# Expert biases mixed on split parts, and two VectorE savings in the routing of a four-stage transformer block

## The chip, the cores and the metric

The kernel runs on one core of a Trainium2 chip. The metric is the device time of one execution in microseconds (us). The core has five engines with instruction queues of their own: TensorE (PE in the profile; its weight loads are PEld), VectorE (DVE), ScalarE (ACT), GpSimd (POOL) and SyncE (SP, which here only issues DMAs). They meet through semaphores.

## The reference

The input is a batch of 8 sequences of 256 tokens with 512 features, so 2048 tokens, which the kernel holds as 16 tiles of 128. Four residual stages follow one another; the change touches the second:

```python
x = x + _L0_attn_ref(_layernorm(x), mask, weight, bias)      # block-sparse linear layer
x = x + _L0_ffn_ref(_layernorm(x), router_weight, router_bias, expert_bias)
x = x + _L1_attn_ref(_layernorm(x), ...)                     # attention on latent keys and values
x = x + _L1_ffn_ref(_layernorm(x), ...)                      # gated feed-forward

# _L0_ffn_ref, with 64 experts and the 8 best of them
logits = flat @ router_weight.T + router_bias
scores = softmax(logits)
topk_w, topk_idx = top_k(scores, 8)
w_sum = topk_w.sum(-1)
w_dense = zeros(T, 64).at[..., topk_idx].add(topk_w)         # 8 of 64 weights kept
bias_mix = w_dense @ expert_bias                             # (T, 64) x (64, 512)
out = flat * w_sum + bias_mix
```

All arithmetic is in float32. The matrix products of the other stages are computed on split operands: a value is rounded to a type that TensorE reads in one pass (F32R, the "hi" part), the remainder is the "lo" part, and three products hi·hi, lo·hi, hi·lo are added up. The product `w_dense @ expert_bias` in the kernel before is one float32 matmul.

## The kernel before, in words

The stage around the change covers about the first tenth of the span. It runs the sparse linear layer (class `SparseLinear`), the routing (`RoutedBias`), and the splitting and first use of the key/value weights together, as a software pipeline written out by hand. One list of steps (`head_steps`) is walked by all five engines: in step s the linear layer works on tiles s-1 to s-4, and the routing, whose own counter is i = s - 5, works on tiles i to i-7, each engine running its part of the linear layer first and its part of the routing after it. Each engine takes its instructions strictly in that order, so an instruction that waits holds up all behind it. The tiles of the routing in one step i are these:

- tile i: ACT applies the layer norm (`h`); tile i-1: PE transposes it (L1054) and ACT copies it to SBUF (`h1t`, L970);
- tile i-2: PE computes the logits (L1046, four matmuls in float32); DVE adds the bias (L998) and later reduces to the negative maximum (L1010);
- tile i-3: ACT takes the exponential (L940); DVE finds the 8 largest (L978), replaces them by zero in a copy (L980), sums and inverts, and subtracts the copy from the exponentials (`r_chosen`, L986): what is left is the 8 chosen weights; POOL combines factors (L923, L926);
- tile i-4: PE transposes `r_chosen` (L1024), ACT scales x (L945) and copies the transposed weights to SBUF (`r_chosen_t`, L950);
- tile i-5: PE multiplies them with the expert biases (L1039; `e_bias` has rows 64 to 127 zeroed); DVE adds the product to x (L991), takes statistics of the new x (L96) and aggregates them (L100); POOL makes the layer norm factors (L104, L108, L110);
- tiles i-6 and i-7: ACT applies the next layer norm, PE transposes (L1032), ACT and DVE write the two parts of the result (`h_hi`, `h_lo`).

The order on PE in one step is: flip of the linear layer (L771), 12 matmuls of it (L823), transpose of `r_chosen` (L1024), transposes for tile i-7 (L1032), expert biases (L1039), logits (L1046), transposes of tile i-1 (L1054), and from step 18 on two tasks of the key/value projection (L1314, L1321). L1024 and L1054 write the same PSUM bank, `ps_t`. Each therefore waits until the last one's content has been read: `await_turn_bank`, whose condition for L1054 is that ACT has copied `r_chosen_t` (`ctc_done`).

POOL has in each step the addition of the linear layer's bias to x (L683), the combination, the layer norm factors of up to three tiles, and from step 9 on one or two pieces of the key/value weights (L73, `kv_w_lo`; each piece waits for its hi part from ACT, and the load of the next but one piece waits until this one is split). At step 7 it zeroes the unused halves of `e_bias` and `r_chosen` (L912, L914).

Of the kernel before, what the change touches and what calls it, by code (L numbers as in the profile page):

```python
# [829 lines left out]
class RouterWeights:  # L830
# [12 lines left out]


class RoutedBias:
# [5 lines left out]
    def __init__(self, sem, sb, bank, x, ident, ln, ln_next, weights, h3, st):  # L851
        self.x, self.ident, self.ln, self.ln_next, self.weights, self.h3 = x, ident, ln, ln_next, weights, h3
        self.h = sb("h1", [P, 2, HID], F32, st)
        self.ht = sb("h1t", [P, 2, HID], F32, st)
# [1 line left out]
        self.logits = sb("logits", [P, 2, EXPERTS], F32, st)
        self.e = sb("r_exp", [P, 2, EXPERTS], F32, st)
        self.rest = sb("r_rest", [P, 2, EXPERTS], F32, st)
        self.chosen = sb("r_chosen", [P, 2, P], F32, st)
        self.chosen_t = sb("r_chosen_t", [P, 2, P], F32, st)  # L860
# [73 lines left out]
    def act_body(self, act, i):  # L934
        t = self.tile(i - 3)
        if t is not None:
            act.wait_ge(self.max_done, t + 1)
# [28 lines left out]
        if t is not None:  # L966
            act.wait_ge(self.t_done, t + 1)
            if t >= 2:
                act.wait_ge(self.l_done, t - 1)
            act.activation(self.ht[:, t % 2, :], self.ps_t, ACT.Copy).then_inc(self.ht_done, 1)  # L970

    def dve_body(self, dve, i):
        t = self.tile(i - 3)
        if t is not None:
# [3 lines left out]
            dve.max(self.top[:, t % 2, :], self.e[:, t % 2, :]).then_inc(self.top_done, 1)  # L978
# [1 line left out]
            dve.match_replace(self.rest[:, t % 2, :], self.top[:, t % 2, :], self.e[:, t % 2, :], 0.0).then_inc(self.rest_done, 1)  # L980
# [3 lines left out]
            if t >= 2:  # L984
                dve.wait_ge(self.ct_done, t - 1)
# [1581 lines left out]
```

## Time and profile before

| | |
|---|---|
| median of 3 runs | 1624.07 us (1623.74 to 1624.19) |
| profiled execution, first to last instruction | 1622.7 us (the page gives no other time of it) |
| busy: PE, PEld | 1607.1 us (99%), 1355.4 us (84%) |
| busy: DVE, ACT, POOL | 1177.5 us (73%), 940.8 us (58%), 829.7 us (51%) |
| chain that ended last: PE, DVE, ACT | 92%, 3%, 2% |
| mean granted clock of TensorE | 0.999 |

Busy shares are averages over stages with different limits; the stage in question is read from the timeline of its engines. In a timeline the rows of one engine overlap a little, since the next instruction starts before the end of the last has been recorded, so what an instruction costs in a row of them is the distance of the starts. A row in brackets at the end, [1.17 <-DVE ...], is idle time before the instruction and what ended it; a wait inside a DVE instruction for something other than a semaphore is not marked and is part of its duration.

### The profile page before, as it was taken

The numbers are of one execution on the slowest core, as the hardware profiler recorded it, in microseconds if no ns is written. First come the engines' busy times: TensorE is split into PE (matmuls) and PEld (weight loads), VectorE is DVE, ScalarE is ACT, GpSimd is POOL, SyncE is SP. The second block draws the span as 40 slices with busy tenths as digits, with TensorE's granted clock in tenths as the row PEclk, the third lists the DMA queues.
The fourth block names the chain that finished last, engine by engine and source line by source line (L and its number), as shares of the span: only waits on it lengthen the run. The fifth ranks groups of instructions, "written<-read, shape, count | busy, mean of one in ns | idle before, by whom it ended". The sixth has DMA issues, their size and how long they took to land.

```text
span 1622.7 us, 26460 instructions
## 1 busy us (share of the span) xinstructions
PE 1607.1 (99%) x8270; PEld 1355.4 (84%) x8270; DVE 1177.5 (73%) x3036; ACT 940.8 (58%) x2512; POOL 829.7 (51%) x1243
## 2 busy tenths in 40 slices
PE   8999999999999999999999999999999999999999
PEld 7887877888888888888888888888888888888887
DVE  7985657677677776776776777767767688788676
ACT  4887566575566656665765666566657443435332
POOL 6852014463464454534634645545446497718752
PEclk9999999999999999999999999999999999999999
DMA  5014662112111121143111111111211111112221
GB/s 176 21 34 144 252 233 92 40 53 66 39 40 53 40 66 39 53 173 114 52 64 42 40 53 39 66 40 53 66 40 27 59 54 64 40 33 92 65 65 53
DMA packets 62491, 115.00 MB, mean 71 GB/s; under 512 B 5584, under 2 KB 25040, under 8 KB 58256
## 3 DMA queue, kind: packets, MB, share of 16 engines
q1 hardware_dynamic: 62352, 113.30, 21.1%
q8 instruction: 68, 1.11, 0.3%
q14 instruction: 71, 0.58, 0.1%
HBM read 84.97 MB, written 28.31 MB: 70 GB/s over the span
## 4 chain that ended last, share of the span: by engine, by line
PE 92%; DVE 3%; ACT 2%; issue 1%; POOL 0%; DMA 0%; SPq 0%; DVEq 0%; ACTq 0%; POOLq 0%
PE ps_q L1982 21%; PE ps_q L1920 19%; PE f_ps_r L2469 11%; PE ps_o L1962 8%; PE f_ps_y L2493 7%; PE ps_s L1938 5%; PE ps_s L1950 5%; PE ps_s L1936 3%; PE kv_banks L1330 2%; PE kv_banks L823 2%; PE kv_banks L1314 2%; PE f_ps_r L2453 1%; PE kv_banks L1321 1%; PE kv_banks L1046 1%; PE kv_banks L1039 1%
## 5 line engine op out<-in xcount | busy, mean ns | idle before, releaser
L1982 PE MATMUL ps_q<-kv_w_hi,o_hi 128*128 128x512 f32 x512 | 202.2, 395 | 0.7 <-issue 0.7
L1982 PE MATMUL ps_q<-kv_w_lo,o_hi 128*128 128x512 f32 x512 | 199.7, 390 | 0.0
L1982 PE MATMUL ps_q<-kv_w_hi,o_lo 128*128 128x512 f32 x512 | 199.6, 390 | 0.0
L73 POOL TENSOR_TENSOR kv_w_lo<-w_raw,kv_w_hi 128x512 fp32r<-128x512 f32 x128 | 163.5, 1296 | 55.2 <-ACT kv_w_hi L68 55.2
L1920 PE MATMUL ps_q<-h_hi,kv_w_hi 128*128 128x512 f32 x448 | 180.0, 402 | 0.0
L1920 PE MATMUL ps_q<-h_lo,kv_w_hi 128*128 128x512 f32 x448 | 175.1, 391 | 0.0
L1920 PE MATMUL ps_q<-h_hi,kv_w_lo 128*128 128x512 f32 x448 | 174.9, 390 | 0.0
L1728 DVE TENSOR_TENSOR x<-ps_q,x 128x512 f32<-128x512 f32 x128 | 88.1, 688 | 96.1 <-PE ps_q L1982 96.0
L1532 ACT ACTIVATE prob<-prob,neg_max 128x128 f32<-128x128 f32 x256 | 100.4, 392 | 92.3 <-DVE neg_max L1698 92.3
L68 ACT ACTIVATE kv_w_hi<-w_raw 128x512 fp32r<-128x512 f32 (+1 forms) x240 | 126.8, 567 | 44.1 <-POOL w_raw L299 42.0
L1474 POOL TENSOR_SCALAR prob<-prob,inv_sum 128x128 f32<-128x128 f32 x256 | 95.3, 372 | 107.1 <-DVE inv_sum L1703 106.9
L68 ACT ACTIVATE o_hi<-ps_o 128x512 fp32r<-128x512 f32 x128 | 76.2, 596 | 125.2 <-PE ps_o L1962 125.1
L73 POOL TENSOR_TENSOR h_lo<-v_raw,h_hi 128x512 fp32r<-128x512 f32 x32 | 41.5, 1296 | 185.7 <-ACT h_hi L68 185.7
L73 DVE TENSOR_TENSOR o_lo<-ps_o,o_hi 128x512 fp32r<-128x512 f32 x128 | 88.2, 689 | 57.1 <-ACT o_hi L68 57.0
L1534 ACT ACTIVATE prob<-prob,neg_max 128x256 f32<-128x256 f32 x256 | 127.0, 496 | 0.0
L1475 POOL TENSOR_SCALAR prob<-prob,inv_sum 128x256 f32<-128x256 f32 x256 | 122.7, 479 | 0.0
L294 POOL TENSOR_TENSOR w_raw<-w_raw 128x512 f32<-128x512 f32 x16 | 20.7, 1296 | 186.7 <-DVE kv_w_lo L73 186.7
L1982 PEld LDWEIGHTS ps_q<-kv_w_lo,o_hi 128*128 128x128 f32 x512 | 96.1, 188 | 20.3
L1982 PEld LDWEIGHTS ps_q<-kv_w_hi,o_hi 128*128 128x128 f32 x512 | 96.2, 188 | 19.5 <-issue 0.9
L1982 PEld LDWEIGHTS ps_q<-kv_w_hi,o_lo 128*128 128x128 f32 x512 | 96.2, 188 | 18.7
L2469 PE MATMUL f_ps_r<-h_hi,kv_w_hi 128*128 128x512 f32 x280 | 109.0, 389 | 0.0
L2469 PE MATMUL f_ps_r<-h_hi,kv_w_lo 128*128 128x512 f32 x280 | 108.9, 389 | 0.0
(247 smaller groups left out, 4805.0 us busy)
## 6 DMA issues: line engine op xcount, KB each, us to landing
w_raw<-in_wq_g SPq DMA_DIRECT2D x16, 1024.0 KB, 4.8
w_raw<-in_wo_g SPq DMA_DIRECT2D x16, 1024.0 KB, 4.8
k_raw<-k_scratch SPq DMA_DIRECT2D x32, 256.0 KB, 3.4
v_raw<-v_scratch SPq DMA_DIRECT2D x32, 256.0 KB, 3.8
f_gate_raw<-in_gate_c SPq DMA_DIRECT2D x10, 512.0 KB, 4.9
f_up_raw<-in_up_c SPq DMA_DIRECT2D x10, 512.0 KB, 3.6
f_down_raw<-in_down_c SPq DMA_DIRECT2D x10, 512.0 KB, 4.0
x<-in_x SPq DMA_DIRECT2D x16, 256.0 KB, 3.1
```

Source lines behind the costliest of these rows:

```text
L68: return act.activation(parts[HI], src, ACT.Copy)
L73: return dve.tensor_tensor(parts[LO], src, parts[HI].bitcast(F32), ALU.subtract)
L1474: pool.tensor_scalar(prob[:, b, h, 0:P], prob[:, b, h, 0:P], inv_sum[:, b, h, 0:1], 1.0, ALU.mult, ALU.mult)
L1475: pool.tensor_scalar(prob[:, b, h, P:3 * P], prob[:, b, h, P:3 * P], inv_sum[:, b, h, 1:2], 1.0, ALU.mult, ALU.mult).then_inc(normed, 1)
L1532: act.activation(prob[:, b, h, 0:P], prob[:, b, h, 0:P], ACT.Exp, scale=-1.0, bias=neg_max[:, b, h, 0:1], accum_out=row_sum[:, b, h, 0:1])
L1534: act.activation(prob[:, b, h, P:3 * P], prob[:, b, h, P:3 * P], ACT.Exp, scale=-1.0, bias=neg_max[:, b, h, 1:2], accum_out=row_sum[:, b, ...
L1728: dve.tensor_tensor(x[:, t, :], ps_q[:, half, :], x[:, t, :], ALU.add).then_inc(y_read, 1)
L1920: done = pe.matmul(ps_q[:, i, :], left[s][:, c, i * HEAD:(i + 1) * HEAD], right[t][:, c, :], start=(c == 0 and m == 0), stop=(c == 1 and m ...
L1962: done = pe.matmul(ps_o[:, half, :], v[i][:, 2 * b + tile, :], prob_t[j][blk], start=(n == 0 and m == 0), stop=(n == len(blocks) - 1 and m ...
L1982: done = pe.matmul(ps_q[:, half, :], o[b][i][:, half, h, :], wo[j][:, h, :], start=(h == 0 and m == 0), stop=(h == GROUP - 1 and m == 2))
L2469: last = pe.matmul(bank(kind, k, name), stationary[a], feed.operand(right)[b][:, c, :], start=(c == 0 and m == 0), stop=(c == 1 and m == 2))
L2493: last = pe.matmul(ps_y[:, t % 4, :], inner[m, n][a][:, t % 4 * P:(t % 4 + 1) * P], down[m][b], start=(m == 0 and i == 0), stop=(m == chun ...
```

## The change

The expert biases are split once into parts: ACT rounds (`e_bias_hi`), POOL subtracts (`e_bias_lo`). The table is loaded twice, into partitions 0 to 63 and 64 to 127, so both parts hold every expert twice. `r_chosen` is now written twice side by side (128 columns), so that its transpose holds the weights of every expert in both halves. ACT copies the transpose with rounding, and a new DVE instruction at the head of its routing step (L975) overwrites the lower half with the remainders. Rounded weights above and remainders below stand in one stationary tile, and two F32R matmuls, one with each part of the biases, replace the one in float32.

The two changes on DVE: the subtraction that makes `r_chosen` moves behind the update of x (L991 in both), and the addition of the router's bias and the reduction to the negative maximum become one instruction (`tensor_tensor_reduce`, which also negates, so the exponential gets scale -1). Several buffers of the routing go from two to one.

```diff
-        eng.dma_start(self.expert_bias[0:EXPERTS, :], expert_bias).then_inc(self.loaded, 16)
+        for half in range(2):
+            eng.dma_start(self.expert_bias[half * EXPERTS:(half + 1) * EXPERTS, :], expert_bias).then_inc(self.loaded, 16)
...
     def set_constants(self, pool, linear):
-        pool.memset(self.weights.expert_bias[EXPERTS:P, :], 0.0).then_inc(self.zeroed, 1)
-        pool.wait_ge(self.zeroed, 1)
-        pool.memset(self.chosen[:, :, EXPERTS:P], 0.0).then_inc(self.zeroed, 1)
-        pool.wait_ge(self.zeroed, 2)
+        pool.wait_ge(self.bias_split, 1)
+        lo_part(pool, self.bias_parts, self.weights.expert_bias[:, :]).then_inc(self.bias_split, 1)
...
     def dve_body(self, dve, i):
+        t = self.tile(i - 4)
+        if t is not None:
+            dve.wait_ge(self.ctc_done, t + 1)
+            dve.tensor_tensor(self.chosen_t[EXPERTS:P, t % 2, :], self.ps_c[EXPERTS:P, 0:P], self.chosen_t[EXPERTS:P, t % 2, :].bitcast(F32),
+                              ALU.subtract).then_inc(self.ctl_done, 1)
...
-            dve.wait_ge(self.rest_done, t + 1)
-            if t >= 2:
-                dve.wait_ge(self.ct_done, t - 1)
-            dve.tensor_tensor(self.chosen[:, t % 2, 0:EXPERTS], self.e[:, t % 2, :], self.rest[:, t % 2, :], ALU.subtract).then_inc(self.chosen_done, 1)
...
+        t = self.tile(i - 3)
+        if t is not None:
+            dve.wait_ge(self.rest_done, t + 1)
+            if t >= 1:
+                dve.wait_ge(self.ct_done, t)
+            kept = [w[:, :].rearrange("p (a n) -> p a n", a=1) for w in (self.e, self.rest)]
+            twice = [w.to_broadcast([P, 2, EXPERTS]) for w in kept]
+            dve.tensor_tensor(self.chosen[:, :].rearrange("p (a n) -> p a n", a=2), twice[0], twice[1], ALU.subtract).then_inc(self.chosen_done, 1)
...
-            dve.tensor_tensor(self.logits[:, t % 2, :], self.ps_l[:, 0:EXPERTS], self.weights.logit_bias[:, :], ALU.add).then_inc(self.lb_done, 1)
+            if t >= 1:
+                dve.wait_ge(self.exp_done, t)
+                dve.wait_ge(self.chosen_done, t)
+            dve.tensor_tensor_reduce(out=self.logits[:, :], in0=self.ps_l[:, 0:EXPERTS], in1=self.weights.logit_bias[:, :], scale=-1.0,
+                                     scalar=3.0e38, op0=ALU.add, op1=ALU.min, accum_out=self.neg_max[:, t % 2:t % 2 + 1]).then_inc(self.max_done, 1)
...
-            self.in_turn_bank = (self.ctc_done, t + 1)
+            self.in_turn_bank = (self.ctl_done, t + 1)
...
-            pe.wait_ge(self.ctc_done, t + 1)
+            pe.wait_ge(self.ctl_done, t + 1)
...
-            pe.matmul(self.ps_m, self.chosen_t[:, t % 2, :], self.weights.expert_bias[:, :], start=True, stop=True).then_inc(self.mix_done, 1)
+            pe.matmul(self.ps_m, self.chosen_t[:, t % 2, :], self.bias_parts[HI], start=True, stop=False)
+            pe.matmul(self.ps_m, self.chosen_t[:, t % 2, :], self.bias_parts[LO], start=False, stop=True).then_inc(self.mix_done, 1)
...
+                if i == 2:
+                    act.wait_ge(weights.loaded, 64)
+                    hi_part(act, routed.bias_parts, weights.expert_bias[:, :]).then_inc(routed.bias_split, 1)
```

VectorE's routing part of one step, in the kernel before, from the search for the 8 largest to the negative maximum (names in brackets are semaphores; those with b_ belong to the routing, `consts` is always set by then):

```order
L978 MAX r_top<-r_exp 128x8 [waits b_combined_done,b_exp_done,consts]
L980 MATCH_REPLACE r_rest<-r_top,r_exp 128x64 [waits b_top_done,consts]
L981 TENSOR_REDUCE r_top_sum<-r_top 128x1
L982 RECIPROCAL r_inv_total<-r_total 128x1
L986 TENSOR_TENSOR r_chosen<-r_exp,r_rest 128x64 [waits b_ct_done,b_rest_done]
L991 SCALAR_TENSOR_TENSOR x<-kv_banks,r_inv_total,x 128x512 [waits b_scaled_done,b_mix_done]
L998 TENSOR_TENSOR logits<-kv_banks,r_bias 128x64 [waits b_exp_done,b_l_done]
L96 BN_STATS bn_ln<-x 128x6 [waits b_x_done,consts]
L73 TENSOR_TENSOR h_lo<-kv_banks,h_hi 128x4x128 [waits b_hi_done]
L1010 TENSOR_REDUCE r_neg_max<-logits 128x1 [waits b_lb_done]
```

And the same part in the changed kernel:

```order
L975 TENSOR_TENSOR r_chosen_t<-kv_banks,r_chosen_t 64x128 [waits b_ctc_done]
L982 MAX r_top<-r_exp 128x8 [waits b_combined_done,b_exp_done,consts]
L984 MATCH_REPLACE logits<-r_top,r_exp 128x64 [waits b_top_done,consts]
L985 TENSOR_REDUCE r_top_sum<-r_top 128x1
L986 RECIPROCAL r_inv_total<-r_total 128x1
L991 SCALAR_TENSOR_TENSOR x<-kv_banks,r_inv_total,x 128x512 [waits b_scaled_done,b_mix_done]
L1000 TENSOR_TENSOR r_chosen<-r_exp,logits 128x128 [waits b_ct_done,b_rest_done]
L1007 ISA logits,r_neg_max<-kv_banks,r_bias 128x64 [waits b_chosen_done,b_exp_done,b_l_done]
L1007 ISA r_neg_max 128x1
L96 BN_STATS bn_ln<-x 128x6 [waits b_x_done,consts]
L73 TENSOR_TENSOR h_lo<-kv_banks,h_hi 128x4x128 [waits b_hi_done]
```

A subtraction at the head is new, and with it a wait for ACT's copy of `r_chosen_t`; `r_chosen` stands one place later and is twice as wide; the reduction behind `h_lo` is gone, and the instruction that took it in waits for `r_chosen`, the one just ahead of it.

TensorE's routing part of one step before, from the transpose of the chosen weights to the next flip of the linear layer:

```order
L1024 MATMUL kv_banks<-ident,r_chosen 128x128 [waits b_ht_done,b_chosen_done]
L1032 MATMUL kv_banks<-ident,h 128x128 [waits b_lo_done,b_h_next_done]
L1032 MATMUL kv_banks<-ident,h 128x128 x3
L1039 MATMUL kv_banks<-e_bias,r_chosen_t 128x512 [waits b_x_done,b_ctc_done]
L1046 MATMUL kv_banks<-router,h1t 128x64 [waits b_lb_done,b_ht_done]
L1046 MATMUL kv_banks<-router,h1t 128x64 x3
L1054 MATMUL kv_banks<-ident,h 128x128 [waits b_ctc_done,b_h_done]
```

And in the changed kernel:

```order
L1030 MATMUL kv_banks<-ident,r_chosen 128x128 [waits b_ht_done,b_chosen_done]
L1038 MATMUL kv_banks<-ident,h 128x128 [waits b_lo_done,b_h_next_done]
L1038 MATMUL kv_banks<-ident,h 128x128 x3
L1045 MATMUL kv_banks<-e_bias_hi,r_chosen_t 128x512 [waits b_x_done,b_ctl_done]
L1046 MATMUL kv_banks<-e_bias_lo,r_chosen_t 128x512
L1053 MATMUL kv_banks<-router,h1t 128x64 [waits b_max_done,b_ht_done]
L1053 MATMUL kv_banks<-router,h1t 128x64 x3
L1061 MATMUL kv_banks<-ident,h 128x128 [waits b_ctl_done,b_h_done]
```

Nothing else moves on this engine. The transposes at the end (L1054, now L1061) wait for the new subtraction of this same step on DVE (`b_ctl_done`) where they waited for ACT's copy of this step (`b_ctc_done`).

## Rows read from the trace of the kernel before

**Rows 1.** Windows, core 0, one step: busy us by engine, clock, DMA share, GB/s.

```profile
core 0: us, PE busy (x) PEld busy (x) DVE busy (x) ACT busy (x) POOL busy (x), PEclk, DMA share, GB/s
64.85:70.73 5.88, 5.88 (x38) 4.86 (x36) 5.80 (x18) 5.06 (x12) 5.16 (x13) 1.00 0.08 22
```

**Rows 2.** Timeline of PE, step 15: start us, us, engine, line, operation.

```profile
71.01 0.60 PE L771 MATMUL kv_banks<-ident,h 128*128 128x128 f32 x4
...
74.75 1.02 PE L1039 MATMUL kv_banks<-e_bias,r_chosen_t 128*128 128x512 f32 x2
...
75.61 1.00 PE L1046 MATMUL kv_banks<-router,h1t 128*128 128x64 f32 x8
...
76.45 0.61 PE L1054 MATMUL kv_banks<-ident,h 128*128 128x128 f32 x4
...
76.89 0.60 PE L771 MATMUL kv_banks<-ident,h 128*128 128x128 f32 x4
```

**Rows 3.** Timeline of PE, F32R matmuls right behind transposes.

```profile
118.70 0.48 PE L1314 MATMUL kv_banks<-h_hi,kv_w_hi 128*128 128x512 f32 x1
119.02 0.39 PE L1314 MATMUL kv_banks<-h_hi,kv_w_lo 128*128 128x512 f32 x1
119.25 0.39 PE L1314 MATMUL kv_banks<-h_lo,kv_w_hi 128*128 128x512 f32 x1
```

**Rows 4.** Timeline of POOL, steps 7/8, then steps 14 and 15.

```profile
36.06 0.52 POOL L912 MEMSET e_bias<- 64x512 f32 x1
...
36.94 1.29 POOL L683 TENSOR_TENSOR x<-x,bias 128x512 f32<-128x512 f32 x1
...
70.25 1.29 POOL L683 TENSOR_TENSOR x<-x,bias 128x512 f32<-128x512 f32 x1
...
72.14 0.57 POOL L108 TENSOR_TENSOR factors_ln<-ve_ln,bn_ln 128x1 f32<-128x1 f32 x1
...
76.38 1.28 POOL L683 TENSOR_TENSOR x<-x,bias 128x512 f32<-128x512 f32 x1
```

**Rows 5.** Timeline of DVE, start of its step 12, then step 14 to 15.

```profile
57.75 0.23 DVE L978 MAX8 r_top<-r_exp 128x8 f32<-128x64 f32 x1
...
70.45 0.23 DVE L978 MAX8 r_top<-r_exp 128x8 f32<-128x64 f32 x1
...
71.12 0.50 DVE L986 TENSOR_TENSOR r_chosen<-r_exp,r_rest 128x64 f32<-128x64 f32 x1
...
72.21 0.21 DVE L998 TENSOR_TENSOR logits<-kv_banks,r_bias 128x64 f32<-128x64 f32 x1
...
73.59 0.21 DVE L1010 TENSOR_REDUCE r_neg_max<-logits 128x1 f32<-128x64 f32 x1
...
76.58 0.23 DVE L978 MAX8 r_top<-r_exp 128x8 f32<-128x64 f32 x1
```

**Rows 6.** Line L986: duration ns min/median/max, first and last start.

```profile
L986 DVE TENSOR_TENSOR r_chosen<-r_exp,r_rest x16: 205/502/1023, 36.9 to 130.2; 128x64 f32<-128x64 f32 x16
```

**Rows 7.** Timeline of PE, transposes of step 12.

```profile
58.82 0.61 PE L1054 MATMUL kv_banks<-ident,h 128*128 128x128 f32 x4
```

**Rows 8.** Timeline of ACT, step 15.

```profile
73.17 0.82 ACT L123 ACTIVATE h<-x,factors_ln 128x512 f32<-128x512 f32 x1 [0.18 <-POOL factors_ln L110]
...
74.93 0.25 ACT L950 ACTIVATE r_chosen_t<-kv_banks 128x128 f32<-128x128 f32 x1
```

**Rows 9.** Timeline of DVE in the attention stage: a tensor_tensor_reduce.

```profile
255.77 0.29 DVE L1696 CUSTOM_DVE_ANT_0 prob<-ps_s,causal 128x128 f32<-128x128 f32 x1
```

**Rows 10.** Groups by line, 40 to 330 us: busy us, mean ns, idle before.

```profile
L73 DVE TENSOR_TENSOR latent_lo<-kv_banks,latent_hi 64x256 fp32r<-64x256 f32 x64 | 27.0, 422 | 12.9 <-ACT latent_hi L68 11.2
```

**Rows 11.** Timeline of all engines, up to PE's wait in step 24.

```profile
127.95 0.21 POOL L104 TENSOR_SCALAR ve_ln<-mv_ln 128x1 f32<-128x1 f32 x1 [1.83 <-DVE mv_ln L100]
...
133.19 0.42 ACT L68 ACTIVATE kv_w_hi<-kv_raw 128x256 fp32r<-128x256 f32 x1 [0.78 <-DMA kv_raw<-in_kv_weights]
...
136.22 0.50 PE L1321 MATMUL kv_banks<-latent_hi,kv_w_hi 128*128 128x512 f32 x1 [1.17 <-DVE latent_lo L73]
```

More of the change, by code:

```diff
@@ L853, in __init__ @@
         self.h = sb("h1", [P, 2, HID], F32, st)
-        self.ht = sb("h1t", [P, 2, HID], F32, st)
+        self.ht = sb("h1t", [P, HID], F32, st)
+        self.bias_parts = [w[:, :] for w in (sb("e_bias_hi", [P, HID], F32R, st), sb("e_bias_lo", [P, HID], F32R, st))]
         self.h_next = sb("h2", [P, 2, HID], F32, st)
[L856 to L860, printed above, removed]
+        self.logits = sb("logits", [P, EXPERTS], F32, st)
+        self.rest = self.logits
+        self.chosen = sb("r_chosen", [P, P], F32, st)
+        self.chosen_t = sb("r_chosen_t", [P, 2, P], F32R, st)
         self.neg_max = sb("r_neg_max", [P, 2], F32, st)
@@ L868, in __init__ @@
         self.ps_c = self.ps_t
-        self.zeroed = sem("b_zeroed")
+        self.bias_split = sem("b_bias_split")
+        self.ctl_done = sem("b_ctl_done")
         self.h_done = sem("b_h_done")
@@ L937, in act_body @@
             act.wait_ge(self.max_done, t + 1)
-            if t >= 2:
-                act.wait_ge(self.chosen_done, t - 1)
-            act.activation(self.e[:, t % 2, :], self.logits[:, t % 2, :], ACT.Exp, bias=self.neg_max[:, t % 2:t % 2 + 1],
+            if t >= 1:
+                act.wait_ge(self.chosen_done, t)
+            act.activation(self.e[:, :], self.logits[:, :], ACT.Exp, scale=-1.0, bias=self.neg_max[:, t % 2:t % 2 + 1],
                            accum_out=self.total[:, t % 2:t % 2 + 1]).then_inc(self.exp_done, 1)
@@ L967, in act_body @@
             act.wait_ge(self.t_done, t + 1)
-            if t >= 2:
-                act.wait_ge(self.l_done, t - 1)
-            act.activation(self.ht[:, t % 2, :], self.ps_t, ACT.Copy).then_inc(self.ht_done, 1)
+            if t >= 1:
+                act.wait_ge(self.l_done, t)
+            act.activation(self.ht[:, :], self.ps_t, ACT.Copy).then_inc(self.ht_done, 1)
     def dve_body(self, dve, i):
+        t = self.tile(i - 4)
[3 more added lines that the diff above has]
+                              ALU.subtract).then_inc(self.ctl_done, 1)
         t = self.tile(i - 3)
@@ L977, in dve_body @@
                 dve.wait_ge(self.combined_done, t - 1)
[L978 removed]
+            dve.max(self.top[:, t % 2, :], self.e[:, :]).then_inc(self.top_done, 1)
             wait_alone(dve, self.top_done, t + 1, self.ln.ready)
[L980 removed]
+            dve.match_replace(self.rest[:, :], self.top[:, t % 2, :], self.e[:, :], 0.0).then_inc(self.rest_done, 1)
             dve.reduce_sum(self.top_sum[:, t % 2:t % 2 + 1], self.top[:, t % 2, :], AX_X)
             dve.reciprocal(self.inv_total[:, t:t + 1], self.total[:, t % 2:t % 2 + 1]).then_inc(self.inv_done, 1)
[L983 to L986 removed]
         t = self.tile(i - 5)
@@ L1006, in dve_body @@
             lo_part(dve, self.tokens(t), self.transposed()).then_inc(self.lo_done, 1)
-        t = self.tile(i - 2)
-        if t is not None:
-            dve.wait_ge(self.lb_done, t + 1)
-            dve.tensor_reduce(self.neg_max[:, t % 2:t % 2 + 1], self.logits[:, t % 2, :], AX_X, ALU.max, negate=True).then_inc(self.max_done, 1)
         t = self.tile(i - 5)
@@ L1043, in pe_body @@
             if t >= 1:
-                pe.wait_ge(self.lb_done, t)
+                pe.wait_ge(self.max_done, t)
             for c in range(KC):
-                last = pe.matmul(self.ps_l[:, 0:EXPERTS], self.ht[:, t % 2, c * P:(c + 1) * P], self.weights.router[:, c, :],
+                last = pe.matmul(self.ps_l[:, 0:EXPERTS], self.ht[:, c * P:(c + 1) * P], self.weights.router[:, c, :],
                                  start=(c == 0), stop=(c == KC - 1))
@@ L1292, in dve_program @@
                 if i == 2:
-                    dve.wait_ge(weights.loaded, 48)
+                    dve.wait_ge(weights.loaded, 64)
                 routed.dve_body(dve, i)
@@ L1340, in pe_program @@
                 if i == 2:
-                    pe.wait_ge(weights.loaded, 48)
+                    pe.wait_ge(weights.loaded, 64)
                 if i == 4:
-                    pe.wait_ge(routed.zeroed, 2)
+                    pe.wait_ge(routed.bias_split, 2)
                 routed.pe_body(pe, i)
```

8 lines of the change are left out of this document (4 added, 4 removed).

## The prediction

> **What bounds the kernel now.** The page first: PE is busy 99% of the span and has 92% of the chain that ended last, with the clock granted throughout. That speaks for any change that shortens PE's queue. But the change touches one stage, so the second view is the windows by step in the part where linear layer and routing run together (steps 10 to 18, about 42 to 94 us). There PE is busy 5.88 of 5.88 us, and DVE 5.80, POOL 5.16 [rows 1]. The third view is the timeline engine by engine, where the reader is to look at the distance from one step to the next. PE: flip to flip 76.89 - 71.01 = 5.88 us [rows 2]. POOL: from one addition of the bias to the next 76.38 - 70.25 = 6.13 [rows 4]. DVE: from one search for the largest to the next 76.58 - 70.45 = 6.13 [rows 5]. So the two helpers are slower than PE in these steps, and it goes well only because they start with a lead. The lead can be read: in step 12 DVE begins its routing part at 57.75 and PE its last transposes at 58.82, 1.07 us later [rows 5, 7]; in step 15 it is 76.58 against 76.45, 0.13 us behind [rows 5, 2]. Nothing waits for that in the kernel before, since these transposes only need ACT's copy, done at 74.93 + 0.25 = 75.18 [rows 8].
>
> **What PE saves.** The float32 matmul with the biases takes 75.61 - 74.75 = 0.86 us of PE's queue [rows 2]. The two that replace it are F32R with 512 columns right behind float32 transposes. There the first costs 119.02 - 118.70 = 0.32, the next 119.25 - 119.02 = 0.23 [rows 3], together 0.55; two of the later kind would cost 0.46. I take 0.55, as it has the same neighbours: 0.31 us saved per tile (0.40 at best), for 16 tiles 5.0 us (6.4).
>
> **What DVE pays and saves in a step.** The new subtraction has 64 partitions and 128 columns, one source in PSUM. Below it stands the addition to the logits, 64 columns from PSUM, 0.21 us [rows 5], above it a 64x256 subtraction from PSUM, 0.42 [rows 10]; I take 0.28, a third of the way, for 128 columns. The addition and the reduction, 0.21 each [rows 5], become one instruction: its nearest row is the same operation at 128 columns, 0.29 [rows 9], at most; at least the 0.21 of the plain addition. That saves 0.13 to 0.21, I take 0.18. `r_chosen` gets 128 columns instead of 64: 0 to 0.1 more than its shortest 0.205 us [rows 6], and the instruction behind now waits for its end, about 0.1 to 0.2 more. Together the DVE part grows by 0.28 - 0.18 + 0.07 + 0.15 = 0.3 us, if nothing else changes.
>
> The move is meant for something else. `r_chosen` takes 0.205 us at its shortest, 0.502 in the median and 1.023 at most [rows 6]; the one at 71.12 ends at 71.62, just behind POOL's addition, 70.25 + 1.29 = 71.54 [rows 5, 4]. It waits inside for POOL. In the median that is 0.3 us, which the move wins if the new place is free, and loses again if not. Behind the update of x, which lies between 71.62 and the logits at 72.21, it comes some 0.6 us later, and POOL is by then at its small factor instructions, such as the 0.57 us at 72.14 [rows 4]. So between -0.3 (free) and +0.3 (0.57 in place of 0.3); I take the free place for half of the steps and the old wait for the others, because POOL's step stays 6.13 and so slides against DVE until they meet. The DVE step then stays near 6.1 us, like POOL's, which the change does not shorten at all.
>
> The Trainium skill (SBUF — State Buffer, Who interferes with whom) says that a DVE instruction with two inputs in SBUF contends with a GpSimd instruction that reads SBUF, and that whichever came second waits until the other is through. The rows of `r_chosen` agree: 205 ns against 1023. By that rule POOL's small instructions, which read SBUF as well, hold the pair too, which no row here shows by itself; it is what the second rival rests on.
>
> **The new wait.** In the changed kernel the last transposes of a step (L1054, now L1061) wait for the new DVE subtraction of the same step. It stands where DVE's search stood: with the times of step 15 it would start at 76.58 and end at 76.86, while PE, 0.31 us earlier than before, would be there at 76.14. PE would wait 0.7 us, more than it has saved; behind it on PE stand the flip of the next step and its 12 matmuls, and for those wait ACT and DVE. In step 12 it would not: 57.75 + 0.28 = 58.03 against 58.82 less 0.31 for each of three tiles, 57.9. So in steps 10 to 12 PE keeps its gain, then the period goes over from PE's 5.57 to the 6.1 of DVE and POOL. From step 12 to step 16 that costs 4 x (6.1 - 5.57) = 2.1 us against PE alone. From step 16 on DVE has no statistics of the linear layer's input left, one of its 128x512 instructions, and PE comes back to its own pace. ACT's copy, the other half of that wait, sits behind an activation that itself waited 0.18 for POOL's factors [rows 8], so a lagging POOL delays the subtraction too.
>
> POOL also starts later: at step 7 its two zero fills, 36.94 - 36.06 = 0.88 us, become one subtraction of 128x512, nearest row 1.29 [rows 4]: 0.4 us later, on the engine whose step is the longest. ACT has one rounding of the table more, once, in a step in which it waits for POOL's factors anyway. The second load of the table lies far ahead of its use.
>
> Sum for steps 10 to 18, nine tiles: 9 x 0.31 = 2.8 saved on PE's queue, 2.8 taken back by the two helpers (2.1 by the longer period, 0.4 by POOL's later start, 0.3 by the first waits at steps 9 and 10, where the subtraction itself must wait for ACT's copy): 0. Bounds +2.8 (nothing taken back) and -4.6 (0.57 more in each of 8 steps).
>
> **Behind it.** Steps 19 to 21 hold two tasks of the projection each, so PE's step is longer, DVE has room, and PE keeps 3 x 0.31 = 0.9. Steps 22 to 24 end in a wait of PE at 136.22, 1.17 us, for DVE, behind ACT, which waited for a load of weights (0.78), whose buffer POOL had to free, and POOL waited 1.83 for DVE's aggregate [rows 11]. The three tiles on PE in these steps are worth nothing, since PE waits there anyway, and the chain itself runs through DVE's routing part, which has 0.28 and 0.1 more ahead of the aggregate: -0.4. The last tile, behind that wait, gives 0.3. Everything after 140 us is unchanged and hangs on PE's tasks, so what is won or lost there carries to the end. Sum: 0 + 0.9 - 0.4 + 0.3 = 0.8 us faster. The span 1622.7 becomes 1621.9; the median of the runs lies 1.4 us above that span, so 1623.2 (before: 1624.07).
>
> What a measurement of this kernel can tell from no change is about 0.2%, 3.2 us; the forecast is below that.
>
> **Rivals.**
> - PE's saving is paid in full: 16 x 0.31 to 0.40, so 1617.7 to 1619.1. For it: PE is busy in every slice, and 5.88 of 5.88 us in a step [rows 1]. Against it: both helpers have longer steps than PE, and the lead they live on is used up by step 15 [rows 2, 4, 5]. In a milder form (helpers absorbed until step 16, tail paid) it is 7 x 0.31 + 0.5 = 2.7: 1621.4. 15% for the full one, 20% for the milder.
> - Slower: `r_chosen` in its new place meets one of POOL's factor instructions in every step, 0.57 us [rows 4], so the DVE step is about 6.6, and PE waits for the new subtraction in each of the 8 steps 10 to 17: -4.6, with the tail's +0.8 1627.9. It decides from 0.4 us per step on (3.2 in all). For it: DVE is the tightest of the three, and the new subtraction stands at the very head of its routing part. Against: from step 16 on DVE has one long instruction less per step. 18%.
> - The forecast, no change within 0.2%: 47%.
>
> The likeliest alone gives 1621.5 to 1625.5; with the rivals the range is 1619.0 to 1628.0, leaving out part of the full payment and the worst of the slower case. Faster by over 0.2% 0.17 (the full payment and a little of the milder), slower 0.18, the rest 0.65.
>
> **What will show it.** Right, step by step: the two F32R matmuls take 0.5 to 0.6 us of PE's starts; in steps 13 to 16 the last transposes on PE show idle time that ends with the new DVE subtraction, and PE's flips are 6.0 to 6.2 us apart; POOL's additions are still 6.1 apart; from step 19 on PE's steps are 0.3 shorter; at about 136 us PE still waits for DVE, as long as before or longer. Wrong: PE's steps 13 to 16 at 5.6 us, or `r_chosen` at 0.27 throughout with a DVE step well below 6 (the first rival); `r_chosen` over 0.6 in most steps (the second). A difference past 150 us that the start of that part does not explain would mean that something else changed.

## The result, and the profile after

The changed kernel takes 1627.66 us in the median (1624.08 for the kernel before beside it, ratio 1.0024, 95% interval 1.0017 to 1.0031): slower by 0.24%, about the 0.2% up to which the forecast called it no change, but on the other side of the kernel before. 1623.2 was predicted, 0.9 faster, with a range up to 1628.0. The profiled execution has a span of 1626.8 us (before 1622.7), and by the page PE is busy 1604.6 us of it (99%), 2.5 us less than before. So the change did take work from PE, and PE still ends 4.1 us later.

Where the time goes is read from the starts of PE's flips, one per step. First four rows of the kernel before, as the yardstick: the flips that open steps 10 and 12, the first projection task, and a wait far behind the stage.

```profile
42.47 0.60 PE L771 MATMUL kv_banks<-ident,h 128*128 128x128 f32 x4
...
53.38 0.60 PE L771 MATMUL kv_banks<-ident,h 128*128 128x128 f32 x4
...
94.19 0.48 PE L1314 MATMUL kv_banks<-h_hi,kv_w_hi 128*128 128x512 f32 x1
...
231.29 0.50 PE L1330 MATMUL kv_banks<-kv_w_hi,latent_hi 128*128 128x512 f32 x1 [0.58 <-ACT kv_stage L1249]
```

The changed kernel, timeline of PE. L1061 are the last transposes of a step, L1045 and L1046 the mixing, L1325 the first projection task.

```profile
42.90 0.63 PE L1061 MATMUL kv_banks<-ident,h 128*128 128x128 f32 x4 [0.75 <-DVE r_chosen_t L975]
43.36 0.60 PE L771 MATMUL kv_banks<-ident,h 128*128 128x128 f32 x4
...
48.42 0.60 PE L771 MATMUL kv_banks<-ident,h 128*128 128x128 f32 x4
...
54.42 0.60 PE L771 MATMUL kv_banks<-ident,h 128*128 128x128 f32 x4
...
67.50 0.60 PE L771 MATMUL kv_banks<-ident,h 128*128 128x128 f32 x4
...
71.16 0.48 PE L1045 MATMUL kv_banks<-e_bias_hi,r_chosen_t 128*128 128x512 f32 x1
71.48 0.39 PE L1046 MATMUL kv_banks<-e_bias_lo,r_chosen_t 128*128 128x512 f32 x1
71.71 1.00 PE L1053 MATMUL kv_banks<-router,h1t 128*128 128x64 f32 x8
73.58 0.63 PE L1061 MATMUL kv_banks<-ident,h 128*128 128x128 f32 x4 [0.87 <-DVE r_chosen_t L975]
74.04 0.60 PE L771 MATMUL kv_banks<-ident,h 128*128 128x128 f32 x4
...
97.64 0.48 PE L1325 MATMUL kv_banks<-h_hi,kv_w_hi 128*128 128x512 f32 x1
...
235.14 0.50 PE L1341 MATMUL kv_banks<-kv_w_hi,latent_hi 128*128 128x512 f32 x1 [0.55 <-ACT kv_stage L1257]
```

The mixing costs 71.71 - 71.16 = 0.55 us where it cost 0.86 [rows 2]. But at the end of the step PE stands 0.87 us for DVE's new subtraction (L975), and the step is 74.04 - 67.50 = 6.54 us long where it was 5.88. Against the kernel before the flips are later by 0.89 us at step 10, 0.49 at step 11, 1.04 at step 12, then 0.66 more in each of steps 12 to 15: 3.68 at step 16, where it stops growing. At the first task it is 3.45, at 235 us 3.85.

DVE in the same step, answering to [rows 5]:

```profile
66.38 0.18 DVE L100 BATCH_NORM_AGGREGATE mv_ln<-bn_ln 128x2 f32<-128x6 f32 x1
66.60 0.30 DVE L975 TENSOR_TENSOR r_chosen_t<-kv_banks,r_chosen_t 64x128 fp32r<-64x128 f32 x1
66.92 0.23 DVE L982 MAX8 r_top<-r_exp 128x8 f32<-128x64 f32 x1
...
67.53 0.16 DVE L986 RECIPROCAL r_inv_total<-r_total 128x1 f32<-128x1 f32 x1
67.72 0.75 DVE L991 SCALAR_TENSOR_TENSOR x<-kv_banks,r_inv_total,x 128x512 f32<-128x512 f32 x1
68.38 0.28 DVE L1000 TENSOR_TENSOR r_chosen<-r_exp,logits 128x128 f32<-128x128 f32 x1
68.84 0.22 DVE L1007 CUSTOM_DVE_ANT_0 logits<-kv_banks,r_bias 128x64 f32<-128x64 f32 x1 [0.17 <-DVE r_chosen L1000]
68.99 0.08 DVE L1007 DVE_READ_ACCUMULATOR2_ANT r_neg_max<- 128x1 f32 x1
68.99 0.69 DVE L96 BATCH_NORM_STATS2 bn_ln<-x 128x6 f32<-128x512 f32 x1
...
73.14 0.29 DVE L975 TENSOR_TENSOR r_chosen_t<-kv_banks,r_chosen_t 64x128 fp32r<-64x128 f32 x1
```

One DVE step is 73.14 - 66.60 = 6.54 us, and apart from the 0.17 in brackets DVE is never idle in it: DVE sets the pace, and PE waits for it. POOL, which had no pause in this step before, now follows: it stands 0.29 us for DVE's reciprocal.

```profile
66.23 1.27 POOL L683 TENSOR_TENSOR x<-x,bias 128x512 f32<-128x512 f32 x1
67.79 0.34 POOL L922 TENSOR_SCALAR r_combined<-factors_ln,r_top_sum,r_inv_total 128x2 f32<-128x2 f32 x1 [0.29 <-DVE r_inv_total L986]
...
68.41 0.68 POOL L108 TENSOR_TENSOR factors_ln<-ve_ln,bn_ln 128x1 f32<-128x1 f32 x1
...
72.78 1.27 POOL L683 TENSOR_TENSOR x<-x,bias 128x512 f32<-128x512 f32 x1
```

A second loss lies at PE's wait of step 24. It was 1.17 us, ending at 136.22 [rows 11]; now it is 2.12, ending at 139.00. Windows over that wait and what follows (busy us by engine, then the granted clock):

```profile
core 0: us, PE busy (x) PEld busy (x) DVE busy (x) ACT busy (x) POOL busy (x), PEclk, DMA share, GB/s
136.88:139.00 2.12, 0.00 (x1) 0.00 (x0) 1.69 (x4) 2.05 (x5) 1.53 (x3) 0.91 0.10 24
139.00:142.00 3.00, 3.00 (x7) 2.42 (x8) 2.42 (x5) 3.00 (x8) 0.00 (x0) 0.50 0.47 158
142.00:143.30 1.30, 1.30 (x7) 0.99 (x7) 0.00 (x0) 0.14 (x1) 1.08 (x4) 0.99 0.62 240
```

For 3 us behind the wait the granted clock is 0.50, the level of 1.2 GHz, and the twelve matmuls there take 139.00 to 143.26, 4.26 us, where they took 2.90 in the kernel before at a clock of 1.00. That is 1.36 us, part of which is made up again by 235 us. The profiled execution took 1628.56 us, 0.9 above the median.

A third, smaller loss lies in the attention stage, past 150 us. PE waits there for DVE where it does not wait in the kernel before:

```profile
272.51 0.66 PE L1961 MATMUL ps_s<-ident,prob 128*128 128x128 f32 x4 [0.22 <-DVE prob_t_lo L73]
```

At 265.26 PE is 3.85 us behind (before 261.41), at 278.19 it is 4.21 (before 273.98). Why DVE is late there the rows don't show.

### The profile page after: what moved, and what is told of

Read it like the earlier page. It is cut to its first block, busy times and chain, and to the rows that moved or that the text cites. A ratio compares the mean times of both kernels' runs of the same rounds, so it can differ in the third digit from the quotient of the medians.

```text
span 1626.8 us, 26480 instructions
## 1 busy us (share of the span) xinstructions
PE 1604.6 (99%) x8270; PEld 1356.9 (83%) x8270; DVE 1176.6 (72%) x3052; ACT 942.1 (58%) x2513; POOL 833.2 (51%) x1242
## 4 chain that ended last, share of the span: by engine, by line
PE 86%; DVE 6%; ACT 2%; issue 2%; DMA 1%; POOL 0%; SPq 0%; DVEq 0%; ACTq 0%; POOLq 0%
PE ps_q L1993 21%; PE ps_q L1931 19%; PE f_ps_r L2480 11%; PE ps_o L1973 8%; PE f_ps_y L2504 7%; PE ps_s L1949 5%; PE ps_s L1961 5%; PE ps_s L1947 3%; PE f_ps_r L2464 1%; PE kv_banks L1341 1%; PE kv_banks L1325 1%; PE kv_banks L1332 1%; DVE latent_lo L73 1%; DVE h_lo L73 1%; DVE bn_ln L96 0%
## 5 line engine op out<-in xcount | busy, mean ns | idle before, releaser
L2480 PE MATMUL f_ps_r<-h_lo,kv_w_hi 128*128 128x512 f32 x280 | 108.9, 389 | 0.0
```

The source lines that it names most:

```text
L2480: last = pe.matmul(bank(kind, k, name), stationary[a], feed.operand(right)[b][:, c, :], start=(c == 0 and m == 0), stop=(c == 1 and m == 2))
```

## Experiments

The theory: in steps 11 to 15 the length of DVE's step decides (6.54 us, PE alone would need 5.57), and it is made of the new subtraction and of what the moved `r_chosen` makes its neighbours wait. Rivals: the place of the new wait on PE, not the length; POOL; the two matmuls; the two savings. Each run was timed in five rounds beside the kernel before; "flips" are the distances in steps 12 to 15.

**Without the subtraction.** The PE wait falls back to ACT's copy. The mixed biases are then other numbers.

```diff
-            dve.tensor_tensor(self.chosen_t[EXPERTS:P, t % 2, :], self.ps_c[EXPERTS:P, 0:P], ..., ALU.subtract).then_inc(self.ctl_done, 1)
...
-            pe.wait_ge(self.ctl_done, t + 1)
+            pe.wait_ge(self.ctc_done, t + 1)
```

> The changed kernel without VectorE's subtraction of the remainders (the lower half of the stationary tile then holds the rounded weights again, so the mixed biases are other numbers); TensorE waits for ACT's copy instead. Theory (the length of DVE's step, 6.53 us against PE's 5.57, sets steps 11 to 17 through the new wait): DVE's step falls by 0.32 to 0.41 to about 6.1, PE's idle time ahead of its last transposes goes, flips are 5.6 to 6.1 us apart, the first projection task starts 3 us earlier (about 95 us), and the granted clock does not fall behind the wait near 136 us: 1623.0 to 1624.5. Rival 1 (POOL's later start and its longer small instructions set the step): flips stay 6.4 to 6.5 apart, 1627. Rival 2 (two split matmuls themselves lose time): no change, 1627.7.

Measured: 1623.97 us, ratio 0.9997 (0.9988 to 1.0006), first task at 93.50. So the loss hangs on the subtraction, and not on the two split matmuls, which this run keeps. But the flips are 6.17 us apart in steps 14 to 16, because DVE's length reaches PE by another way: the transposes for tile i-7 wait for DVE to empty their bank (PE, then POOL and DVE of that step).

```profile
73.78 0.63 PE L1036 MATMUL kv_banks<-ident,h 128*128 128x128 f32 x4 [0.31 <-DVE h_lo L73]
...
70.58 1.30 POOL L683 TENSOR_TENSOR x<-x,bias 128x512 f32<-128x512 f32 x1
...
76.75 1.29 POOL L683 TENSOR_TENSOR x<-x,bias 128x512 f32<-128x512 f32 x1
...
71.56 0.46 DVE L998 TENSOR_TENSOR r_chosen<-r_exp,logits 128x128 f32<-128x128 f32 x1
72.20 0.23 DVE L1005 CUSTOM_DVE_ANT_0 logits<-kv_banks,r_bias 128x64 f32<-128x64 f32 x1 [0.17 <-DVE r_chosen L998]
```

Here `r_chosen` lasts 0.46 instead of 0.28: it starts while POOL's addition is still running (until 71.88) and ends behind it. So DVE cannot run away from POOL, whose additions are 76.75 - 70.58 = 6.17 us apart in this run with no pause between. The clock behind the wait, 2.30 us long here, fell too, against what the theory said.

**The subtraction earlier on DVE,** ahead of the linear layer's `turned_lo`:

```diff
+        subtract()
         if 3 <= i - 2 < TILES:
             self.turned_lo(dve, i - 2)
```

> The changed kernel with the subtraction moved up on DVE, ahead of the linear layer's rounding of the turned tile, so some 1.2 us earlier in each step; DVE's step keeps its length. Theory (length of DVE's step): the subtraction comes 1.2 us earlier once, then PE catches up with DVE again and waits as before; flips in steps 13 to 16 still 6.5 apart; 1.2 us gained once at most: 1626.3 to 1627.0. Rival (the place of the wait costs, about 0.8 us in each of 7 steps): PE's waits for it vanish altogether, flips 5.6 to 6.0 apart, 5 us gained: 1622.5.

Measured: 1628.82 us, 1.0029 (1.0019 to 1.0040), flips 6.45 apart. Theory and rival were both wrong in the sum. The rival falls, since the pace stays DVE's wherever the wait stands (PE's idle time is now split, 0.34 for `h_lo` and 0.26 for the subtraction). The theory's gain of 1.2 us did not come either: the earlier subtraction finds ACT's copy not there yet, so that DVE itself stands longer in steps 9 and 10, 2.60 and 1.39 us where it was 1.63 and 0.42.

```profile
42.32 0.29 DVE L976 TENSOR_TENSOR r_chosen_t<-kv_banks,r_chosen_t 64x128 fp32r<-64x128 f32 x1 [2.60 <-ACT r_chosen_t L950]
```

**A buffer of its own for the weights left after the search,** so that the fused instruction need not wait for `r_chosen`:

```diff
-        self.rest = self.logits
+        self.rest = lambda t: self.weights.expert_bias[:, 0:EXPERTS] if t >= 1 else self.logits[:, :]
...
-                dve.wait_ge(self.chosen_done, t)
+                if t == 1:
+                    dve.wait_ge(self.chosen_done, t)
```

> The changed kernel with a buffer of its own for the weights that are left after the search (the table of biases, whose float32 form is no longer read then), so that the fused add and minimum no longer waits for r_chosen's end. Theory (length of DVE's step): that wait of about 0.2 us and the pause behind r_chosen go from DVE's step, 0.25 us, flips 6.25 to 6.3 apart, in 5 to 6 steps 1.3 to 1.5 us: 1626.2. Rival (POOL sets the step): DVE has 0.25 us idle instead, flips stay 6.5 apart, 1627.7.

Measured: 1625.49 us, 1.0010 (1.0001 to 1.0018), flips 6.27 apart, 0.27 less than in the changed kernel, and PE's wait falls from 0.87 to 0.60. `r_chosen` and the fused instruction are now 0.20 apart instead of 0.46:

```profile
67.11 0.28 DVE L1002 TENSOR_TENSOR r_chosen<-r_exp,e_bias 128x128 f32<-128x128 f32 x1
67.31 0.22 DVE L1010 CUSTOM_DVE_ANT_0 logits<-kv_banks,r_bias 128x64 f32<-128x64 f32 x1
```

The theory's size per step is right, and POOL as the pacemaker is out. The median gained 2.2 where 1.3 to 1.5 were expected, since the quarter of a microsecond counts in all eight steps from 11 to 18 and not in five or six: the first task is 2.6 us earlier (95.02), 2.1 of it by these steps. The other 0.5 is there from the flip of step 3 on (12.43 against 12.88), ahead of the routing; the rows give no cause for it.

**Spare matmuls in the wait of step 24:**

```diff
+                if i == 19:
+                    pe.wait_ge(routed.max_done, TILES)
+                    for _ in range(9):
+                        pe.matmul(routed.ps_l, routed.chosen_t[:, 0, :], routed.bias_parts[HI], start=True, stop=True)
```

> The changed kernel with nine F32R matmuls of 512 columns whose results nobody reads, put on TensorE at the wait near 137 us (idle for 2.1 us in the changed kernel). Theory (PE's granted clock falls to 0.50 for 3 us because PE has idled there for 2.1 us, and that costs 1.36 us): the clock stays 1.00 through 137 to 143 us, the twelve matmuls behind take 2.9 us instead of 4.26, 1.4 us gained: 1626.3. Rival (the clock falls whatever PE does, or the loss is made up later): no change, 1627.7; if the nine matmuls last beyond the wait, up to 0.5 slower: 1628.2.

```profile
136.75:138.90 2.15, 2.15 (x10) 1.44 (x9) 1.69 (x4) 2.08 (x5) 1.56 (x3) 1.00 0.11 18
138.90:141.90 3.00, 3.00 (x13) 2.19 (x14) 2.42 (x5) 2.79 (x8) 0.05 (x1) 1.00 0.51 162
```

The clock stays 1.00, and in the profiled execution the wait near 235 us ends at 234.13, 1.0 us earlier; 0.15 of that was there at the first task (97.49). The median is 1627.30 (1.0021, 1.0012 to 1.0030), 0.36 lower where 1.4 was expected, and these intervals don't tell it from nothing. So in the profiled executions filling the wait goes with a clock that stays, and the fall cost nearly 1 us; in the median that is not shown. Of the changed kernel's twelve executions eight lie between 1627.3 and 1627.9 and four, the profiled one among them, at 1628.5 or above; whether the fall is what parts them is not shown.

**The savings one by one.** Three runs: the kernel before with the two savings and float32 mixing; the changed kernel with `r_chosen` back in its old place; and the changed kernel with neither saving, split mixing alone.

```diff
+++ chosen_back: r_chosen directly behind the reciprocal, ahead of the update of x
             dve.reciprocal(...).then_inc(self.inv_done, 1)
+            dve.wait_ge(self.rest_done, t + 1)
+            ...
+            dve.tensor_tensor(self.chosen[:, :]..., twice[0], twice[1], ALU.subtract).then_inc(self.chosen_done, 1)
+++ split_only: that, and the fused instruction taken apart
-            dve.tensor_tensor_reduce(out=self.logits[:, :], ...).then_inc(self.max_done, 1)
+            dve.tensor_tensor(self.logits[:, :], ..., ALU.add).then_inc(self.lb_done, 1)
...
+            dve.tensor_reduce(self.neg_max[...], self.logits[:, :], AX_X, ALU.max, negate=True).then_inc(self.max_done, 1)
```

> The kernel before, float32 mixing kept, with the two VectorE savings alone (r_chosen behind the update of x, addition and maximum in one instruction, PE waiting for that one). Theory (the savings save little on DVE, 0.02 to 0.2 us of its step of 6.13, and PE with its own 5.88 us a step is what counts there): flips 5.88 apart, r_chosen 0.2 to 0.3 us throughout, the wait of PE near 136 us shorter by 0.1 to 0.5: 1623.5 to 1624.2. Rival 1 (the two savings are worth something by themselves and the split mixing takes it back): 1622 or below. Rival 2 (the savings themselves cost, by the waits they bring): 1625.5 or above.

> The changed kernel with r_chosen back ahead of the update of x, still 128 columns wide; fused addition and subtraction of remainders kept. Theory (the move wins the wait for POOL inside r_chosen, 0.2 to 0.3 us, and loses as much through the instruction behind it that waits for its end): DVE's step 6.4 to 6.6 as in the changed kernel, r_chosen at 0.4 to 0.6 us in the median: 1627.0 to 1628.2. Rival 1 (the move is what made the step longer): flips 6.2 apart, 1625.7. Rival 2 (the move is worth its full 0.3 us, and at 128 columns more): flips 6.8 apart, 1629.5.

> The changed kernel without the two VectorE savings: split mixing alone, r_chosen ahead of the update of x, addition and maximum two instructions. Theory (the terms of DVE's step add up): 6.31 of the run chosen_back, plus 0.16 for the second instruction, flips 6.45 to 6.5 apart, 1627.3 to 1628.3, so about the changed kernel's time: the two savings are worth nothing together, since the move costs what the fusion saves. Rival 1 (the savings are what costs): flips 6.2 or less, 1625.5. Rival 2 (the savings are worth what their names say, 0.4 us a step): flips 6.9, 1630.

Measured: savings alone 1623.47 us (0.9998, 0.9989 to 1.0007), flips 5.88; `r_chosen` back 1627.03 (1.0017, 1.0008 to 1.0026), flips 6.31 from step 13 on; split mixing alone 1627.95 (1.0022, 1.0013 to 1.0031), flips 6.43. The terms add up: the fusion saves 6.43 - 6.31 = 0.12 a step, and the move then adds 6.54 - 6.31 = 0.23. Together the "savings" lengthen the step by 0.1. The expectation for `r_chosen` back met the time but was wrong in how: the flips lie as near to its first rival's 6.2 as to its own 6.4, so the move did lengthen the step, and in its old place `r_chosen` does not wait for POOL any more. There it stands right behind POOL's addition (66.07 + 1.27 = 67.34):

```profile
66.07 1.27 POOL L683 TENSOR_TENSOR x<-x,bias 128x512 f32<-128x512 f32 x1
...
67.27 0.15 DVE L986 RECIPROCAL r_inv_total<-r_total 128x1 f32<-128x1 f32 x1
67.34 0.28 DVE L992 TENSOR_TENSOR r_chosen<-r_exp,logits 128x128 f32<-128x128 f32 x1
67.65 0.75 DVE L997 SCALAR_TENSOR_TENSOR x<-kv_banks,r_inv_total,x 128x512 f32<-128x512 f32 x1
68.31 0.21 DVE L1005 CUSTOM_DVE_ANT_0 logits<-kv_banks,r_bias 128x64 f32<-128x64 f32 x1
```

From the reciprocal to the fused instruction it is 1.04 us here and 68.84 - 67.53 = 1.31 in the changed kernel. And with the savings alone the new place is not free: `r_chosen` starts at 70.55, inside POOL's addition (69.86 + 1.28 = 71.14), and lasts 0.68.

**The length alone, without the new wait.** The kernel before, with two copies that nobody reads at the head of DVE's routing part for tiles 0 to 8:

```diff
+        if t is not None and t < 9:
+            for n in range(2):
+                dve.tensor_copy(self.spare[:, n, :], self.ident[:, :])
```

> The kernel before, in which DVE copies the identity matrix twice (128x128 each, nobody reads it) at the head of its routing part for tiles 0 to 8, 0.3 to 0.4 us a step, about what the subtraction adds, with no wait of PE for it. Theory (the length of DVE's step counts by itself once its lead is used up, the new wait only makes it felt some steps sooner): DVE's step 6.4 to 6.5, PE waits for DVE's rounding of the turned tile from about step 13 on, 1625 to 1626.5. Rival (only the new wait couples PE to DVE): flips stay 5.88, 1623.7 to 1624.4.

```profile
66.69 1.42 DVE L976 COPY r_spare<-ident 128x128 f32<-128x128 f32 x2
...
66.61 1.28 POOL L683 TENSOR_TENSOR x<-x,bias 128x512 f32<-128x512 f32 x1
...
71.09 0.63 PE L1036 MATMUL kv_banks<-ident,h 128*128 128x128 f32 x4 [1.04 <-DVE h_lo L73]
```

Measured: 1631.83 us (1.0049, 1.0036 to 1.0061). The dose came out three times too large, as the copies end just behind POOL's addition (67.89), 1.42 us where the pair costs 0.33 at its first place. But the verdict does not hang on the size: DVE's step is 7.1 us, and PE's flips are 7.1 apart, although PE has no new wait. The lead carried until step 13; from then on DVE's length is PE's.

**Looking for a version that keeps the gain.** Split mixing only where DVE has room (tiles 9 to 15), float32 mixing in front of it, with the filled wait; then with a buffer for the weights left; then with the float32 mixing over 128 rows, the lower half zero, as before; last with the table of biases split only at steps 16 and 18.

```diff
-            pe.matmul(self.ps_m, self.chosen_t[:, t % 2, :], self.bias_parts[HI], start=True, stop=False)
-            pe.matmul(self.ps_m, self.chosen_t[:, t % 2, :], self.bias_parts[LO], start=False, stop=True).then_inc(self.mix_done, 1)
+            if t < LATE:
+                pe.matmul(self.ps_m, self.early_t[0:EXPERTS, t % 2, :], self.weights.expert_bias[0:EXPERTS, :], start=True, stop=True).then_inc(self.mix_done, 1)
+            else:
+                ...
+++ mix_late_128_rows
+                pe.matmul(self.ps_m, self.early_t[:, t % 2, :], self.weights.expert_bias[:, :], start=True, stop=True)
```

> The changed kernel, in which tiles 0 to 8 are mixed in float32 as before (no subtraction of remainders, PE waits for ACT's copy) and only tiles 9 to 15 on split parts, with the nine spare matmuls at the wait near 137 us. Theory (in the steps with the linear layer DVE's length counts, behind them PE's): up to step 18 as the kernel before, flips 5.9 apart, from step 19 on 0.3 us less in each of three steps, a wait filled so that the clock stays: 1622.3 to 1623.3. Rival (the chain through DVE to the wait near 137 us sets the end whatever PE saves before it): 1623.5 to 1624.5.

> The same with a buffer of its own for the weights left after the search, so that DVE's step is 0.25 us shorter throughout. Theory: flips 5.88 (PE alone), the chain through DVE behind step 18 shorter by 0.25 in each of 3 to 5 steps: 1621.3 to 1622.5. Rival (POOL or ACT sets that chain): as the run without that buffer, 1622.3 to 1623.3.

> As mix_late_rest_fill (tiles 0 to 8 in float32, later tiles on split parts, a buffer for the weights left, spare matmuls at the wait near 137 us), but the float32 mixing over 128 rows, the lower 64 of the stationary tile zero, as in the kernel before, instead of over 64 rows. Theory (the 64 rows, 0.40 us more of PE's queue a step, were what kept that run at 6.27 us a step; DVE at about 5.9 leaves PE alone): flips 5.88 apart, from step 19 on 0.3 less a step, no fall of the clock near 137 us: 1621.5 to 1622.7. Rival 1 (the form of the mixing does not matter, PE's step is 6.27 for another reason): 1626.5. Rival 2 (the chain through DVE to the wait near 137 us sets the end): 1623.3 to 1624.

> As mix_late_128_rows, but the table of biases is split (ACT's rounding, POOL's remainder, 1.28 us) only at steps 16 and 18, ahead of tile 9, and not at step 7, where POOL and ACT are late for the step behind. Theory (the splitting at step 7 costs 0.5 to 1.0 us at step 9 that nothing gives back): the flip of step 9 at about 42.3 instead of 43.5 us, later steps 1 us earlier throughout, the first projection task at 94.0, the end 1622.3 to 1623.0. Rival (the wait for DVE near 137 us takes it back): 1623.5, as mix_late_128_rows.

The first two missed: 1626.89 (1.0019, 1.0010 to 1.0028) and 1626.73 (1.0018, 1.0009 to 1.0027). No wait stands on PE in their steps 12 to 15, and yet the flips are 6.27 apart. The rows of PE in such a step, first with 64 rows, then with 128:

```profile
65.02 1.12 PE L1048 MATMUL kv_banks<-e_bias,r_early_t 64*128 64x512 f32 x2
66.08 1.10 PE L1058 MATMUL kv_banks<-router,h1t 128*128 128x64 f32 x8
67.02 0.61 PE L1066 MATMUL kv_banks<-ident,h 128*128 128x128 f32 x4
```

```profile
69.90 1.02 PE L1049 MATMUL kv_banks<-e_bias,r_early_t 128*128 128x512 f32 x2
70.76 1.00 PE L1059 MATMUL kv_banks<-router,h1t 128*128 128x64 f32 x8
71.60 0.61 PE L1067 MATMUL kv_banks<-ident,h 128*128 128x128 f32 x4
```

The matmul over half the rows costs 1.06 us instead of 0.86, the logits behind it 0.94 instead of 0.84, and the transposes ahead of it 0.52 instead of 0.43: 0.4 us a step. The second of these runs with 128 rows (and the zeros that they need) has flips 5.88 apart and 1623.52 us (0.9997, 0.9988 to 1.0006): the cause of the miss is the rows. It was still 0.8 us above what was hoped for, since the flip that opens step 10 came at 43.50 instead of 42.47. Splitting the table later removes that. The flip (the expectation calls it that of step 9) stands at 42.50, the first task at 94.03:

```profile
42.50 0.60 PE L772 MATMUL kv_banks<-ident,h 128*128 128x128 f32 x4
```

1622.47 us, ratio 0.9991 (0.9982 to 1.0000): 5 us faster than the changed kernel, and against the kernel before a gain of 1.7 us at the edge of what can be told. It comes with the filled wait, the buffer and the savings; no run separates what the split mixing has in it.

## Why the prediction was wrong

- **PE's saving**: 0.55 for the pair, 0.31 saved. Right.
- **The new wait, its place and its releaser**: forecast 0.7 us from about step 13 on; measured 0.77 to 0.87 from step 11 to step 15, released by L975. Right in kind, but it came sooner: the forecast's own numbers for step 12, 58.03 for DVE and 57.9 for PE, already gave a wait of 0.1 where it read none.
- **DVE's step stays near 6.1**: this is the step that failed. It is 6.54. The terms stood there: 0.28 for the subtraction (0.32, and 0.09 more ahead of it), 0.18 saved by the fusion (0.15), 0.15 for the wait behind `r_chosen` (0.17 marked, 0.26 against the run with a buffer of its own). They come to 0.3 in the forecast. The mistake was to let the move of `r_chosen` cancel this: half free place, half old wait, and POOL's pace as the ceiling. Even by these terms the step was not 6.1: 0.3 gained in half of the steps is 0.15 a step, so 6.13 + 0.32 - 0.15 = 6.3, and steps 12 to 15 cost 2.9 instead of 2.1, 0.8 more, as much as the whole gain that was forecast. The place was free (0.27 to 0.29 us in every step but the first, against 0.50 at 71.12 [rows 5]), and gave nothing all the same: from the reciprocal to the logits it is 1.31 us, before 72.21 - 71.05 = 1.16 by the start of the reciprocal in its trace. What the waiting for POOL had cost came back as the wait of the fused instruction, and as 0.12 between the reciprocal and the update of x (67.72 - 67.53 = 0.19; 0.07 in the run with the earlier subtraction, whose step was 6.45; why, the rows don't tell). With what was measured the sum is 6.13 + 0.32 + 0.09 + 0.15 - 0.15 = 6.54: the subtraction, the 0.09 ahead of it, the stretch from the reciprocal to the logits, less the fusion. The forecast let the step grow by 0.3 and took that back; it grew by 0.41, with the free place already in it.
- **What follows from it**: 2.1 us of longer steps were forecast for steps 12 to 15, 4 x (6.54 - 5.57) = 3.9 came, and step 11 was already 6.00 long. From step 16 on PE was to be back at its own pace, 0.31 less a step; steps 16 to 18 gave back 0.23 in all, with PE still waiting 0.18 for L975 in steps 16 and 17. At the first task the forecast had PE level with the kernel before, and it is 3.45 behind.
- **POOL's later start**: 37.45 instead of 36.94, 0.5; forecast 0.4. The run with the late table shows what it was worth together with ACT's rounding, 1 us at step 10.
- **The rival that was slower** had the price (1627.9, DVE's step at 6.6, PE waiting in each step) and the wrong cause: `r_chosen` waits for nobody in the changed kernel, and it is POOL that waits for it (0.68 instead of 0.57 at L108). That the range reaches up to the measured time is due to this rival's price, and so luck. The mechanism exists, in the runs without the subtraction, where `r_chosen` meets POOL's 1.28 us addition, not a factor instruction. The Trainium skill (SBUF — State Buffer, Who interferes with whom) has the pair of SBUF ports that DVE and GpSimd share held for a whole instruction by whichever came first; the rows agree, in both directions (0.46 for DVE behind POOL, 0.68 for POOL behind DVE).
- **The tail**: PE came to its wait of step 24 1.83 us late (136.88 against 135.05) where it was 3.45 late at the first task, so it won back 1.62 in steps 19 to 24. The longer wait took 0.95 of that (2.12 against 1.17), which leaves 0.67 (2.78 late at 139.00) where the forecast had 0.9 - 0.4 = 0.5. That PE would wait longer at about 136 us was said; that the clock falls behind it was not, nor the 0.36 at about 272 us.

## What to carry to other kernels

When a helper engine already has a longer step than the engine it feeds and lives on a lead, every tenth of a microsecond added to its step is paid once per step from the moment the lead is gone, whether a new wait was added or not; so sum the helper's step start to start first, and let an uncertain gain widen the range, not cancel a certain cost. Moving an instruction away from a contended moment is worth only what its new neighbours do not lose by it, above all the one that overwrites its source. And look where the other engines have room before using a cheaper form everywhere: here the split mixing lost in the tiles ahead of step 18, and the version with the lowest time keeps it for those behind, with a gain at the edge of what can be told.

## What the runs showed of the hardware

- A float32 matmul over 64 rows between matmuls over 128 rows made PE's step 0.4 us longer (1.06 against 0.86 for itself, the rest at its neighbours). The Trainium skill (TensorEngine Tiling (Array Packing), Key Properties) says that a change of the tiling mode drains TensorE. The rows fit that, as the neighbours lose time too; a drain by itself they don't show.
- The granted clock fell to 0.50 behind waits of PE of 1.89 to 2.30 us in five profiled executions, and stayed at 1.00 behind one of 2.00 and others of 0.81, 0.83 and 1.17; nine spare matmuls in the wait kept it at 1.00.
- Two plain copies on DVE, 0.33 us at their first place, took 1.42 beside POOL's addition and ended just behind it. The Trainium skill (SBUF — State Buffer, SBUF: two separate sides) says that a float32 copy within SBUF uses the pair of ports shared with GpSimd; the rows agree.
